# First graph's rows in two equal halves with their own moments, and idle products in place of idle transposes

### What does this kernel compute?

```python
A = (adj != 0)
h = layernorm(x)
for i in range(3):
    m = h @ weight[i]
    aggr = einsum('bst,bsd->btd', A, m)
    gi, gh = aggr @ w_ih.T + b_ih, h @ w_hh.T + b_hh     # each split in r, z, n
    r, z = sigmoid(i_r + h_r), sigmoid(i_z + h_z)
    n = tanh(i_n + r * h_n)
    h = (1 - z) * n + z * h
x = x + h
y = layernorm(x)
mask = one_hot(top_k(y @ Wg + bg, 2)).sum(-2)            # 8 experts
out = x + einsum('ted,te->td', gelu(y @ W1 + b1) @ W2 + b2, mask)
```

### Which lines change?

The first transfer of graph 0's rows now has four tiles, the second four, each with its own semaphore. VectorE takes the moments of the first four tiles when they are there, and then those of the other four; GpSimd's first power waits for the first half alone. TensorE's 16 idle transposes become 8 idle products of the identity with itself, into bank Z, and 12 more such products stand after the biases' transpose, ahead of the turn of graph 0's first chunk, and 3 after the turn of its second.

```diff
-        WARM = 16
-        FIRST_X = 5
+        WARM = (8, 12, 3)
+        FIRST_X = CT
...
-            sp.dma_start(x2[:, FIRST_X:T, :], x.rearrange("b (t p) d -> b p t d", p=P)[0, :, FIRST_X:T, :]).then_inc(x_in[0], 16)
+            sp.dma_start(x2[:, FIRST_X:T, :], x.rearrange("b (t p) d -> b p t d", p=P)[0, :, FIRST_X:T, :]).then_inc(x_second, 16)
...
-            pool.wait_ge(ln_veps, 1)
+            pool.wait_ge(half_step, 3)
             nc.gpsimd.tensor_tensor(rstd[:, 0:CT], veps[:, 0:CT], mhalf[:, 0:CT], ALU.pow).then_inc(ln_first, 1)
             pool.wait_ge(ln_first, 1)
             nc.gpsimd.tensor_tensor(shift[:, 0:CT], shift[:, 0:CT], rstd[:, 0:CT], ALU.mult).then_inc(ln_first, 1)
+            pool.wait_ge(ln_veps, 1)
...
+            def first_moments(c, s_stats, s_mv, s_veps, more):
+                rows = slice(CT * c, CT * c + CT)
+                dve.wait_ge((x_in[0], x_second)[c], 16)
+                for t in range(CT * c, CT * c + CT):
+                    ins = nc.vector.bn_stats(stats[:, t, :], x2_tile(0, t))
+                ins.then_inc(s_stats, 1)
+                dve.wait_ge(s_stats, 1)
+                for t in range(CT * c, CT * c + CT):
+                    ins = nc.vector.bn_aggr(mv[:, t, :], stats[:, t, :])
+                ins.then_inc(s_mv, 1)
+                dve.wait_ge(s_mv, 1 + more)
+                nc.vector.tensor_scalar(shift[:, rows], mv[:, rows, 0], -1.0, None, ALU.mult)
+                nc.vector.tensor_scalar(veps[:, rows], mv[:, rows, 1], EPS, None, ALU.add).then_inc(s_veps, 1)
...
-            input_norm(0)
+            first_moments(0, half_step, half_step, half_step, 1)
+            first_moments(1, ln_stats, ln_mv, ln_veps, 0)
...
-            for i in range(WARM):
-                nc.tensor.transpose(TR[1][:, 0:P], ident[:, :], ident[:, :])
+            def idle_products(n):
+                for i in range(n):
+                    nc.tensor.matmul(Z[:, 0:P], ident[:, :], ident[:, :], start=True, stop=True)
+
+            idle_products(WARM[0])
...
             nc.tensor.transpose(BIASES, brow, ident[0:6, 0:6]).then_inc(biases_turned, 1)
+            idle_products(WARM[1])
             input_turn(0, 0)
             pe.wait_ge(ln_second, 1)
             input_turn(0, 1)
+            idle_products(WARM[2])
```

More of the change, by code:

```diff
@@ L311, in gnn_ffn @@
         ln_first = sem("ln_first")
+        x_second = sem("x_second")
+        half_step = sem("half_step")
         ln_second = sem("ln_second")
@@ L889, in input_norm @@
             def input_norm(nb):
-                dve.wait_ge(x_in[min(nb, 2)], 16 if nb else 32)
+                dve.wait_ge(x_in[min(nb, 2)], 16)
                 need(dve, ln_xn, nb)
```

### What did one profiled run look like?

The page is one execution under the profiler, slowest core; times in us unless marked ns, Lnnn a source line. Parts: engine busy times, 40 slices in busy tenths (PEclk is TensorE's granted clock), DMA queues, the critical chain, the costliest instruction groups (busy, mean ns, idle before and its releaser), DMA issues.

```text
span 662.9 us, 12000 instructions
## 1 busy us (share of the span) xinstructions
PE 633.2 (96%) x3703; PEld 540.9 (82%) x3703; DVE 486.0 (73%) x1303; ACT 339.5 (51%) x728; POOL 339.9 (51%) x337
## 2 busy tenths in 40 slices
PE   7999999999999999999999998999999997999993
PEld 5787887777878878877886778999998777998993
DVE  4767787897698788779768887867754686985543
ACT  4436337337534733743663287666662336673440
POOL 2212322346636646654665832371723777777773
PEclk9999999999999999999999999999999998999997
DMA  9515613211511502231171116486541145653333
GB/s 326 170 48 161 220 65 109 82 49 51 207 45 56 214 17 88 98 134 49 47 216 33 56 41 225 140 246 193 170 129 52 52 112 133 174 158 93 94 82 107
DMA packets 71690, 78.61 MB, mean 119 GB/s; under 512 B 10174, under 2 KB 57676, under 8 KB 71628
## 3 DMA queue, kind: packets, MB, share of 16 engines
q1 hardware_dynamic: 63392, 62.62, 29.9%
q0 software_dynamic: 7168, 14.69, 7.5%
q10 hardware_dynamic: 1068, 0.53, 0.3%
HBM read 56.71 MB, written 21.10 MB: 117 GB/s over the span
## 4 chain that ended last, share of the span: by engine, by line
PE 49%; POOL 18%; DVE 14%; issue 9%; ACT 5%; DMA 4%; POOLq 0%; DVEq 0%; SPq 0%
PE banks L1354 20%; POOL got L651 16%; PE banks L1347 13%; PE banks L1506 5%; PE banks L1476 5%; PE banks L1309 3%; DMA stage<-in_adj_dram 2%; PE banks L1330 2%; DVE stats L879 1%; ACT xr L710 1%; ACT rt L779 1%; PE banks L1463 1%; ACT rt L769 1%; DVE ag_lo L1093 1%; DVE rt L1125 1%
## 5 line engine op out<-in xcount | busy, mean ns | idle before, releaser
L1347 PE MATMUL banks<-A,hN_hi 128*128 128x512 f32 x384 | 153.4, 399 | 0.2
L1347 PE MATMUL banks<-A,hN_lo 128*128 128x512 f32 x384 | 150.1, 391 | 0.0
L632 POOL DMA_INDIRECT sorted_x<-xr,rows_now x112 | 117.1, 1046 | 54.0 <-issue 31.5
L651 POOL DMA_INDIRECT got<-sorted_y,slots x112 | 110.6, 987 | 55.9 <-issue 55.9
L619 POOL TENSOR_TENSOR zh<-zt,hT 128x512 f32<-128x512 f32 x42 | 54.7, 1301 | 156.3 <-ACT zt L771 156.2
L1347 PEld LDWEIGHTS banks<-A,hN_hi 128*128 128x128 f32 x384 | 72.1, 188 | 17.3 <-DVE hN_lo L1048 2.8
L757 ACT ACTIVATE ag_hi<-banks 128x512 fp32r<-128x512 f32 x48 | 28.6, 596 | 111.7 <-PE banks L1347 111.7
L1347 PEld LDWEIGHTS banks<-A,hN_lo 128*128 128x128 f32 x384 | 72.2, 188 | 14.2
L1476 PE MATMUL banks<-xT,w 128*128 128x128 f32 x512 | 63.6, 278 | 6.4 <-DVE w L1178 6.2
L1476 PEld LDWEIGHTS banks<-xT,w 128*128 128x128 f32 x512 | 60.2, 193 | 7.8 <-DVE w L1178 7.4
L1354 PE MATMUL banks<-ag_hi,wi_hi 128*128 128x512 f32 x144 | 59.1, 411 | 3.4 <-DVE ag_lo L1093 3.1
(11 more groups left out here) (183 smaller groups left out, 1264.3 us busy)
## 6 DMA issues: line engine op xcount, KB each, us to landing
stage<-in_adj_dram SPq DMA_DIRECT2D x64, 512.0 KB, 5.3
xg<-sorted_x SPq DMA_DIRECT2D x128, 64.0 KB
sorted_y<-yo SPq DMA_DIRECT2D x32, 256.0 KB
out_dram<-x SPq DMA_DIRECT2D x7, 512.0 KB, 3.3
sorted_x<-xr,rows_now POOLq DMA_INDIRECT x112
got<-sorted_y,slots POOLq DMA_INDIRECT x112
sorted_x<-zeros SPq DMA_DIRECT2D x18, 64.0 KB
w_raw<-in_L_ffn_W_dram SPq DMA_DIRECT2D x1, 1024.0 KB, 5.9
```

Source lines behind the costliest of these rows:

```text
L632: nc.gpsimd.indirect_dma_start(out=sorted_x[round_of(b)], out_offset=bass.IndirectOffsetOnAxis(ap=rows_now[:, t, k:k + 1].bitcast(U32), ax ...
L651: nc.gpsimd.indirect_dma_start(out=got[:, q % 2, t, j, :], out_offset=None, in_=sorted_y[r], in_offset=bass.IndirectOffsetOnAxis(ap=y_rows ...
L1347: ins = nc.tensor.matmul(AG[c], h[:, t, :], A[b % 2 if b < LAST else 0][:, t, CH * c:CH * c + CH], start=(t == 0 and h is hidden(l, hN_hi) ...
```

### How fast was the old version?

| | |
|---|---|
| median of 3 runs | 665.71 us (664.22 to 666.31) |
| profiled execution, its own time | 664.62 us |
| span in the profile | 662.9 us |
| busy share of the span: PE, DVE, ACT, POOL | 96%, 73%, 51%, 51% |
| first moments (DVE L879) start, released by the rows' transfer | 7.25 us |
| first power on POOL (L678) | starts at 9.94 us, takes 1.42 us |
| normalised first half on ACT (L844), four tiles | starts at 11.68 us, takes 1.65 us |
| weight loads of L1566 (128x128) on PEld | 0.34 us each up to the one at 10.13 us, then 0.19 us at 10.77 us |

### Faster or slower?

About level: a run takes 0.22% less time than it did.

The kernel with the change takes 664.04 us (median of 20 runs, 663.14 to 665.04), the kernel before 665.53 us (median of 20 runs, 663.69 to 667.06). The ratio is 0.9978, with a 95% interval of 0.997 to 0.9986: about 1.5 us (0.9 to 2.0 us) faster. The forecast was 666.3 us, slower, and no lower than 664.3 us, so it missed in its direction and in its range.

A forecast was written before the change was run, and what follows sets the result against it. The prediction took a start-up chain across engines, then TensorE after about 18.6 us, as the bound. With the aggregation near 19.5 instead of 18.65 us, the sum was about 0.8 us later: 666.3 us, between 664.3 and 667.7.

The forecast's parts named there:

- the twelve idle products hold the rows back: Ahead of the first turn: TensorE is busy until near 14.7 us, 1.3 us behind 13.38 us, so earlier rows gain nothing.
- where the idle products end: On TensorE at the start: fused-weight products end at 11.58 us, biases' transpose at 11.74, twelve idle products near 14.7 us.
- The price of an idle product: On TensorE: a 128-column f32 product takes 0.25 us at the late rate.
- the cause named for the other side: At the start: first eight products lift the clock before the fused products; aggregation at 17.9 us, time 664.9 us.
- the 0.8 us of loss in the forecast's sum: Start of the aggregation: near 19.5 instead of 18.65 us, so about 0.8 us later in sum.
- VectorE's own chain behind the low part: Ahead of the aggregation: 3.0 us of VectorE's work in fixed order, from hT_lo's end to the second wi_lo's end.
- the three last idle products free: Behind the second turn on TensorE: the three idle products fill a wait and cost nothing.
- a shift of the start reach the end nearly whole: From start to end: TensorE is almost never idle after about 18.6 us, so a start shift carries through nearly whole.

### Why was the prediction wrong?

**The main cause of the measured 1.5 us.** The twelve idle products fill the time in which TensorE waited for the first rows, and its clock stays at full speed through the start; the kernel before runs the nine products with the hidden state, and sometimes more, at half clock. In four traces of the kernel before, the aggregation of graph 0 started at 18.65, 19.39, 19.69 and 19.49 us, 19.3 us on average; in two traces of the change at 18.18 and 18.07 us, 18.1 us on average. That is 1.2 us, inside the measured 0.9 to 2.0 us. In the three slower starts the fused products (those of the fused weights) are done by 10 us, TensorE then stands idle 3.1 to 3.5 us until the rows come at 13.1 to 13.2 us, the granted clock falls to 0.50 (1.2 GHz of 2.4) between 12.3 and 13.5 us and stays there until 19.1 to 20.3 us. One of them, with the clock back just after 19 us:

```profile
13.21 1.97 PE L1309 MATMUL banks<-ident,xn 128*128 128x128 f32 x8 [3.54 <-ACT xn L844]
...
15.83 0.77 PE L1354 MATMUL banks<-hT_hi,wh_hi 128*128 128x512 f32 x1 [0.65 <-DVE hT_lo L1248]
...
19.49 0.39 PE L1347 MATMUL banks<-A,hN_hi 128*128 128x512 f32 x1
```

Here the state products (those with the hidden state) run from 15.83 to 19.49 us, 3.66 us. With the change they start at 15.22 us and take 2.34 us, and 0.62 us of waiting follows: 0.61 + 1.32 - 0.62 = 1.31 us gained.

The runs without the halves show the same cause. With all idle products but the old rows and moments the kernel took 664.42 us (ratio 0.9977), with twelve idle products alone in the gap 664.29 us (0.9979): the products give the whole gain of the change without the halves, and those in the gap are enough for it.

A trace shows one execution. For the others there is the mean granted clock over the whole kernel, which does not say where the clock was half. Its median is 0.988 in 66 executions of the kernel before, 0.992 in 20 of the change, and 0.993 in twelve each with all products and the old rows and with the gap alone filled. The difference of 0.004 is 5.3 us less at half clock out of 663. Within one kernel the time goes with it too: of 31 executions of the kernel before, the four at 0.990 or more took 664.1 to 665.6 us, the six at 0.985 or less 667.1 to 668.1 us. The hold is not a certainty. The clock stayed at 1.00 up to 25 us in all four traces with the twelve and the three products, but with the gap alone filled it fell near 16 us in the one execution that was traced.

**Right: the twelve idle products hold the rows back.** The forecast said that rows that come earlier are worth nothing behind twelve products. With the halved rows and moments alone, without idle products, the kernel took 663.62 us (ratio 0.9959), with only the first eight products 663.33 us (0.9964); with the change it takes 0.9978 of before. The first turn (the transposes of the first rows) starts at 9.56 and 9.65 us without the twelve products, up to 3.8 us ahead of the 13.38 us of the forecast's trace, where the forecast had 1.5 to 3 us, and at 13.12 us with them. The halves would bring some 2.3 to 2.7 us; in the change the products take their place instead of adding to them. The closest pair, measured side by side: with the halves and sixteen transposes first, the kernel took 664.57 us with the twelve and three products and 663.62 us without them. So the products behind the fused weights cost about 1 us once the rows come early. The intervals of the two ratios just overlap (0.9966 to 0.999 and 0.9943 to 0.9974), but with the first eight products only, 663.33 us in the same comparison, it comes out the same way.

**Wrong: where the idle products end.** This is the step that turned the sign. The forecast let the fused-weight products end at 11.58 us as in the first trace and the twelve idle ones near 14.7 us, so that the aggregation would start at 19.5 us. The fused products ended at 10.25 us, and the idle products at 13.28 us; the first turn started at 13.12 us (records overlap), 1.6 us ahead of the forecast, and the aggregation at 18.18 us, 1.3 us ahead of it. In that first trace the fused products took 3.53 us, in the ten other traces of all kernels, with or without the change, 2.20 us: the half clock in which that trace ran them was taken as a fixed cost. The price of an idle product, 0.25 us, was right: 2.94 us for twelve.

**Wrong: the cause named for the other side.** The forecast gave as the strongest way to a faster kernel that the fused products end near 10.1, the turn starts at 12.9 and the aggregation at 17.9 us. That is nearly what came (10.25, 13.12 and 18.18 us), but its cause was to be that the first eight products lift the clock. With the sixteen transposes back in their place the kernel took 664.57 us (0.9978), and the fused products took 2.20 us all the same. The six weight turns that follow took 0.88 us with the halves alone and the sixteen transposes ahead, at full rate before any product had run; over all traces they took 0.88 to 1.54 us behind sixteen transposes and 0.87 to 1.54 us behind eight products. Which of the two ran first did not decide it. The Trainium skill, in "TensorE: Matmul & The Clock Gate", Part 4, says that the full clock does not engage for transposes, which do not count as activity of TensorE in the way products do. The trace does not agree for this kernel's idle transposes.

**Wrong, and the root of the miss: one trace was taken for the kernel.** The sum started from an aggregation at 18.65 us. The profiled execution's own time, 664.62 us, lay 1.1 us below the median of 665.71 us, and nothing was made of it. Over four traces the kernel before starts its aggregation at 19.3 us on average, 0.65 us later. Between the 0.8 us of loss in the forecast's sum and the 1.5 us of gain lie 2.3 us: 1.3 us are the idle products' earlier end, 0.65 us this start, and the remaining 0.3 us are open. (The sum from 665.71 us gives 666.5 us; the forecast named 666.3 us and gave no reason for the 0.2 us.) Measured from the 19.5 us of the three slower starts, even the mistaken start at 19.5 us would have meant no loss. The clock's moments differ from one execution of the same program to the next, by 1.9 us in its fall (12.3 to 14.2 us) and by 2.7 us in its return (17.6 to 20.3 us). Its first rise moves too: the same six weight turns took 1.54, 1.30, 1.06 and 0.88 us in the four traces. The Trainium skill, in "TensorE: Matmul & The Clock Gate", Part 1, calls the number of matmuls at the low clock after the start run-variable for one and the same kernel. The traces agree.

**Right: VectorE's own chain behind the low part.** The forecast had the aggregation wait for 3.0 us of VectorE's work behind the low part of the first turned rows; with the change it ran from 15.08 us (end of the first low part) to 18.08 us (end of the second fused weight's low part), 3.00 us, and TensorE waited 0.62 us for it at full clock. This is why a full clock gave 1.3 us in the products, of which only 0.7 us were left behind them. The forecast also had the three last idle products free: they end at 14.82 us, ahead of the low part that the next product waits for, at 15.08 us.

**What stays open.** The forecast let a shift of the start reach the end nearly whole. That holds only roughly. Against the average start of 19.3 us the aggregation came 1.0 us earlier with all products and the old rows (gain 1.5 us), 1.8 us earlier with the change and the sixteen transposes put back (1.4 us), 2.5 us with the first eight products only (2.4 to 2.6 us) and 3.2 us with the halves alone (2.3 to 2.7 us), each start from one trace. With the halves alone the first aggregation ends 2.5 us ahead of the first trace of before, but graph 2's, near 131 us, only 1.8 us ahead, and by 316 us it is 1.4 us. The second trace of the change was 0.5 us ahead of the same trace at 24 us and 0.8 us behind it at 354 us. Nothing was run on what moves these later stretches. The tail past 504 us adds its own spread: from the first to the last of 112 gathers the traces of all kernels have 147.1 to 148.8 us.

### What carries over to other kernels?

Put idle work only where the engine would otherwise stand idle, and count it against the time at which its real input can come: here twelve products kept the clock but held rows that were ready 3 us earlier, and the products alone did as well as both parts, the earlier rows alone better. Before a start-up chain is summed to tenths, compare the profiled execution's time with the median, and where a clock falls or rises in the chain take several traces of the same kernel.

### What was not expected of the hardware?

- The same program, traced four times, had the second rise of its clock near 17.6, 20.3, 19.8 and 19.1 us. A clock at half shows in the length of records more surely than in the granted clock: in the first trace the granted clock reads 1.00 from the start, while weight loads took 0.34 us up to 10.13 us and 0.19 us from 10.77 us; later in that trace they took 0.33 us at a granted 0.50 and 0.19 us at 1.00.
- A gap does not always cost the clock: with the halves alone TensorE idled 1.59 us ahead of the second turn and kept 1.00 up to 25 us; with eight products in place of the sixteen transposes it idled 1.79 us there and the clock fell near 12.8 us. Each is one trace.
- The first power of four values per partition on GpSimd took 1.42 us in all six traces with the moments taken together, and 1.05 us in all five with the moments by halves. The second took 1.01 us in the six and 1.01 to 1.85 us in the five. Why was not tried.
